# Gates, second norm and gate logits moved into the stages ahead of them, in an early-fusion transformer block

### What is the reference?

```python
x_norm = _ln(x, ln_w, ln_b)
qkv = x_norm @ Wqkv + bqkv
params = (silu(x @ Wb1) @ Wb2).reshape(B, L, H, 5)
# sem_amp, ctx_amp: sigmoid of params 0, 2; sem_phase, ctx_phase: tanh of 1, 3 times pi
interference = tanh(sem_amp * ctx_amp * cos(sem_phase - ctx_phase)) * temp
gate = sigmoid(interference)
kv_gated = einsum('blhd,blhe->blhde', k_f, v_f) * (1.0 + gate)[..., None, None]
...                      # causal sums, per-head norm of out_num / den
x = x + attn_out @ Wproj + bproj
...
x2 = norm of x           # the "second norm": mean and deviation of each row
logits = x2 @ gate_w + gate_b      # 8 columns; a ninth, x2 @ v_w + v_b
# the two largest logits of a row choose its experts; rows are then sorted by expert
```

### What does the change do?

The gates are computed in two parts: the first six pairs (18 tiles) while the products of the last two pairs run, the last two pairs' at the start of the attention pipeline. The second norm moves from VectorE to ScalarE and is done per pair inside the pipeline, as are its square root and reciprocal; the transposes (two tiles or one at a time, a "group", in the free part of bank 6) and logits (bank 7) follow inside it, one group per two steps, with 14 steps behind the last unit instead of 4. The stores of the first six pairs are issued ahead of the transfers of `w2` and `w1`, those of the last two behind them. `x2`, `x2T` and the logits get other places in SBUF.

```diff
 @block.sync
+            for i in range(PAIRS - 2):
+                store_rows(i)
             sp.wait_ge(s["scores_done"], UNITS)
             sp.dma_start(w2, a["w2"]).then_inc(s["w2_in"], 16)
 ...
             sp.dma_start(w1, a["w1"]).then_inc(s["w1_in"], 16)
-            with sp.Fori(0, PAIRS // 2) as it:
-                for w in range(2):
-                    i = it * 2 + w
-                    sp.wait_ge(s["x2_ready"], i + 1)
-                    sp.dma_start(x2d[:, ds(3 * i, 3), :], x2[:, w]).then_inc(s[f"x2_stored{w}"], 16)
+            for i in range(PAIRS - 2, PAIRS):
+                store_rows(i)
 @block.gpsimd
-            pool.wait_ge(s["gates_ready"], 1)
             for i in range(PAIRS):
+                pool.wait_ge(s["gates_ready"], 1 if i < PAIRS - 2 else 2)
 @block.scalar
+            def gate_amplitudes(part):
+                act.wait_ge(s["par_taken"], 1 + (EARLY, SLOTS)[part])
+                at = GATES[part]
+                for k in range(4):
+                    last = A.activation(gt[:, k, at], pv[:, at, k], ACT.Tanh, scale=0.5 if k % 2 == 0 else 1.0)
+                last.then_inc(s["gate_tanh"], 1)
+            def gate_phases(part):
+                act.wait_ge(s["phase_ready"], part + 1)
+                A.activation(gt[:, 3, GATES[part]], gt[:, 1, GATES[part]], ACT.Sin, scale=HALF_PI).then_inc(s["sin_ready"], 1)
+            def gate_values(part):
+                act.wait_ge(s["inter_ready"], part + 1)
+                A.activation(gt[:, 1, GATES[part]], gt[:, 0, GATES[part]], ACT.Tanh, scale=0.25).then_inc(s["inter_tanh"], 1)
+                act.wait_ge(s["inter_tanh"], part + 1)
+                A.activation(gt[:, 2, GATES[part]], gt[:, 1, GATES[part]], ACT.Tanh, scale=temp[:, 1:2]).then_inc(s["gate_ready"], 1)
 ...
+                    if c == 1 and final:          # in take_products of the last pair
+                        gate_values(0)
+            gate_amplitudes(0)
             take_products(PAIRS - 2, 0)
             ...
+            gate_phases(0)
             take_products(PAIRS - 1, 1, final=True)
+            gate_amplitudes(1)
             ...
             image_score_copy(0)
+            gate_phases(1)
 ...
+            def token_norm(i, k):
+                n = 3 * i + k
+                act.wait_ge(s["scale2_ready"], i + 1)
+                if i >= 2 and k == 0:
+                    act.wait_ge(s[f"x2_stored{i % 2}"], 16 * (i // 2))
+                    act.wait_ge(s["x2T_psum"], 2 * i - 2)
+                A.activation(x2[:, i % 2, k], h[:, n, :], ACT.Identity, scale=ln[:, 1, n:n + 1], bias=ln[:, 2, n:n + 1]).then_inc(s["x2_ready"], 1)
+            def token_copy(g):
+                act.wait_ge(s["x2T_psum"], g + 1)
+                if g >= 1:
+                    act.wait_ge(s["logit_psum"], g)
+                wide = 256 * (2 - g % 2)
+                A.activation(x2T[0:DH, :, :].rearrange("p u n -> p (u n)")[:, 0:wide], bank[6][0:DH, 0:wide], ACT.Copy).then_inc(s["x2T_taken"], 1)
-            for step in range(UNITS + 3):
+            for step in range(UNITS + 13):
                 # even steps: wide_scales, image_score_copy, then
+                    if step >= 14:
+                        token_copy(m - 7)
                     # squares, then
+                    if step % 4 == 0 and 12 <= step < 12 + 4 * PAIRS:
+                        token_norm(step // 4 - 3, 2)
                 # odd steps: image_score_copy, then
+                    if step == 1:
+                        gate_values(1)
                     # deviations, then
+                    if step % 4 == 1 and 9 <= step < 9 + 4 * PAIRS:
+                        token_deviations(step // 4 - 2)
                     # masked_queries, image_keys, then
+                    if step % 4 == 3 and 11 <= step < 11 + 4 * PAIRS:
+                        for j in range(2):
+                            token_norm(step // 4 - 2, j)
 @block.tensor
             def head_sums(q):
+                if q >= 6:
+                    pe.wait_ge(s["x2T_taken"], q - 5)
             def project_text(q):
+                if q >= 6:
+                    pe.wait_ge(s["logit_taken"], q - 5)
+            def token_transposes(g):
+                pe.wait_ge(s["dev_ready"], min(g + 6, B))
+                if g >= 1:
+                    pe.wait_ge(s["x2T_taken"], g)
+                for j in range(2 - g % 2):
+                    n = 3 * (g // 2) + 2 * (g % 2) + j
+                    pe.wait_ge(s["x2_ready"], n + 1)
+                    for f in range(2):
+                        last = nc.tensor.transpose(bank[6][0:DH, 256 * j + 128 * f:256 * j + 128 * (f + 1)],
+                                                   x2[:, g // 2 % 2, n % 3, DH * f:DH * (f + 1)], C("ident"))
+                last.then_inc(s["x2T_psum"], 1)
+            def logits(g):
+                pe.wait_ge(s["x2T_taken"], g + 1)
+                pe.wait_ge(s["text_res"], min(g + 5, B))
+                if g >= 1:
+                    pe.wait_ge(s["logit_taken"], g)
+                for j in range(2 - g % 2):
+                    at = bank[7][:, D + (NE + 1) * j:D + (NE + 1) * (j + 1)]
+                    nc.tensor.matmul(at, x2T[0:DH, j, 0:128], gw[0:DH, 0, :], start=True, stop=False)
+                    last = nc.tensor.matmul(at, x2T[0:DH + 1, j, 128:256], gw[0:DH + 1, 1, :], start=False, stop=True)
+                last.then_inc(s["logit_psum"], 1)
-            for step in range(UNITS + 4):
+            for step in range(UNITS + 14):
                 # even steps: scores, spread, then
+                    if step >= 14:
+                        token_transposes(m - 7)
                 # odd steps: scores, then, ahead of project_text, project_images and head_sums
+                    if step >= 15:
+                        logits(m - 7)
 @block.vector
+            # phase_differences, interferences and gate_factors: the gates' steps of before, on GATES[part]
             finish_products(PAIRS - 2, 0)
+            phase_differences(0)
             finish_products(PAIRS - 1, 1, final=True)   # with interferences(0) ahead of its qk_finish
             ...
             masked_scores(0)
+            gate_factors(0)
             image_values(0)
+            phase_differences(1)
-            for step in range(UNITS + 5):
+            for step in range(UNITS + 15):
+                # after masked_scores: interferences(1) at step 1, gate_factors(1) at step 2
+                # even steps, last:
+                    if step >= 16:
+                        take_logits(m - 8)
+                    if step % 4 == 2 and 10 <= step < 10 + 4 * PAIRS:
+                        token_scales(step // 4 - 2)
+                if step == UNITS + 8:
+                    dve.wait_ge(s["logit_taken"], 12)
+                    best(0, EARLY)
```

More of the change, by code:

```diff
@@ L173, in early_fusion_block @@
         zeroed = rat[0]
+        x2 = carve_r(128, 6 * D).rearrange("p (u s n) -> p u s n", u=2, s=3)
+        x2T = carve_r(DH + 1, 512).rearrange("p (u n) -> p u n", u=2)
         qm = carve_r(DH, 2 * 2 * 2 * 2 * NT).rearrange("p (w f s k n) -> p w f s k n", w=2, f=2, s=2, k=2)
@@ L238, in early_fusion_block @@
         spec = sb("spec", [128, 4, D])
[L239 to L242, removed]
+        tail2 = (NE + 2) * W1C
+        lg = within(arena1, tail2, 128, SLOTS * (NE + 1)).rearrange("p (s n) -> p s n", s=SLOTS)
+        m8 = within(arena1, tail2 + SLOTS * 9, 128, SLOTS * 8).rearrange("p (s n) -> p s n", s=SLOTS)
+        ix = within(arena1, tail2 + SLOTS * 17, 128, SLOTS * 8).bitcast(U32).rearrange("p (s n) -> p s n", s=SLOTS)
         ixf = sb("ixf", [128, 2, SLOTS])
@@ L310, in _, with store_rows @@
             sp.dma_start(xwin, a["xwin"]).then_inc(s["windows_in"], 16)
+            x2d = x2_rows.rearrange("(s p) n -> p s n", p=128)
+            def store_rows(i):
+                sp.wait_ge(s["x2_ready"], 3 * (i + 1))
+                sp.dma_start(x2d[:, 3 * i:3 * i + 3, :], x2[:, i % 2]).then_inc(s[f"x2_stored{i % 2}"], 16)
+            for i in range(PAIRS - 2):
+                store_rows(i)
             sp.wait_ge(s["scores_done"], UNITS)
@@ L319, in _ @@
             sp.dma_start(w1, a["w1"]).then_inc(s["w1_in"], 16)
-            for w in range(2):
-                sp.sem_inc(s[f"x2_stored{w}"], 16)
-            x2d = x2_rows.rearrange("(s p) n -> p s n", p=128)
-            with sp.Fori(0, PAIRS // 2) as it:
-                for w in range(2):
-                    i = it * 2 + w
-                    sp.wait_ge(s["x2_ready"], i + 1)
-                    sp.dma_start(x2d[:, ds(3 * i, 3), :], x2[:, w]).then_inc(s[f"x2_stored{w}"], 16)
+            for i in range(PAIRS - 2, PAIRS):
+                store_rows(i)
             sp.wait_ge(s["recurrence_done"], 1)
@@ L408, in _ @@
             for w in range(2):
-                pool.wait_ge(s[f"x2_stored{w}"], 16 + 8 * PAIRS)
+                pool.wait_ge(s[f"x2_stored{w}"], 8 * PAIRS)
             pool.wait_ge(s["lists_ready"], 1)
@@ L484, in rows_take @@
```

(156 more changed lines are left out.)

5 lines of the change are left out of this document (removed).

### What does the profiler show before the change?

How to read it: one execution, slowest core, us unless ns; L and a number is a source line. 1 busy time by engine, 2 the same in 40 slices (tenths; PEclk the granted TensorE clock), 3 DMA queues, 4 the chain that set the end, 5 groups by cost and what they waited for, 6 DMA issues and landing times.

```text
span 660.4 us, 12643 instructions
## 1 busy us (share of the span) xinstructions
PE 543.9 (82%) x4042; PEld 456.9 (69%) x4043; DVE 374.4 (57%) x1083; ACT 290.5 (44%) x704; POOL 143.6 (22%) x132
## 2 busy tenths in 40 slices
PE   0999988999966888888468796999999999999900
PEld 0978965555634666666367475999999999999900
DVE  3396894444444677877525882554566345455416
ACT  0011215575774444443122101776677666776600
POOL 0032521101000000000000002334344444443240
PEclk9996997999985999999755696999999999999965
DMA  7730000000000000002952001011112111111166
GB/s 197 307 161 1 0 1 0 1 0 0 0 1 0 2 1 2 2 2 104 377 214 71 0 1 31 26 48 42 42 47 41 48 42 42 47 42 42 31 180 199
DMA packets 21879, 39.59 MB, mean 60 GB/s; under 512 B 5790, under 2 KB 18852, under 8 KB 21280
## 3 DMA queue, kind: packets, MB, share of 16 engines
q1 hardware_dynamic: 15364, 28.08, 12.4%
q0 software_dynamic: 4608, 9.44, 4.9%
q10 hardware_dynamic: 1870, 1.61, 1.1%
HBM read 29.99 MB, written 9.11 MB: 59 GB/s over the span
## 4 chain that ended last, share of the span: by engine, by line
PE 62%; DVE 17%; ACT 6%; issue 6%; DMA 5%; ACTq 1%; POOL 1%; DVEq 0%; SPq 0%; POOLq 0%
PE bank L1011 16%; PE scores_ps L985 5%; PE bank L985 5%; PE bank L749 5%; DVE arena L1187 4%; PE scores_ps L989 3%; PE bank L989 3%; PE scores_ps L816 3%; PE scores_ps L757 3%; PE bank L663 2%; DMA x_rows<-vx 2%; DVE h L1600 2%; PE bank L966 2%; DVE rows L1068 2%; PE bank L688 2%
## 5 line engine op out<-in xcount | busy, mean ns | idle before, releaser
L1011 PE MATMUL bank<-arena,vx 128*128 x576 | 106.2, 334 | 0.0
L1011 PEld LDWEIGHTS bank<-arena,vx 128*128 128x128 f32 x576 | 92.3, 190 | 5.7
L620 ACT ACTIVATE arena<-arena 128x1158 f32 x48 | 56.0, 1169 | 60.5 <-ACT vx L632 34.4
L413 POOL DMA_INDIRECT rows<-x_rows,place_c x48 | 46.9, 977 | 128.1 <-DVE place_c L1417 113.8
L424 POOL DMA_INDIRECT planes<-place_a,place_c x48 | 47.8, 995 | 119.7 <-ACT place_a L650 119.7
L1590 DVE TENSOR_TENSOR place_a<-bank,place_a 128x192 f32<-128x192 f32 x48 | 17.2, 358 | 79.4 <-PE bank L1011 65.2
L632 ACT ACTIVATE vx<-scores_ps,arena 128x128 f32<-128x128 f32 x144 | 39.8, 375 | 25.5 <-PE scores_ps L989 25.2
L632 ACT ACTIVATE vx<-bank,arena 128x128 f32<-128x128 f32 x144 | 39.8, 375 | 15.7 <-PE bank L989 15.7
L816 PE MATMUL scores_ps<-rows,arena 32*128 32x256 f32 x192 | 24.7, 458 | 20.4 <-ACT arena L549 12.8
L1187 DVE TENSOR_TENSOR arena<-scores_ps,cst 128x876 f32<-128x876 f32 x32 | 34.2, 1069 | 10.9 <-PE scores_ps L820 9.1
L985 PE MATMUL scores_ps<-vx,arena 128*128 128x128 f32 x288 | 37.3, 281 | 0.0
(11 more groups left out here) (298 smaller groups left out, 1183.8 us busy)
## 6 DMA issues: line engine op xcount, KB each, us to landing
arena<-in_w_dram SPq DMA_DIRECT2D x1, 4632.0 KB, 15.0
arena<-in_w_dram SPq DMA_DIRECT2D x1, 4608.0 KB, 13.9
arena<-in_xwin_dram SPq DMA_DIRECT2D x1, 3888.0 KB
arena<-in_wpatch_dram SPq DMA_DIRECT2D x5, 729.0 KB
arena<-planes SPq DMA_DIRECT2D x4, 768.0 KB, 9.4
x_rows<-vx SPq DMA_DIRECT2D x8, 288.0 KB, 2.3
out_dram<-h SPq DMA_DIRECT2D x2, 768.0 KB
cst<-in_consts_dram SPq DMA_DIRECT2D x1, 1045.5 KB, 5.7
```

What stands on the lines that cost most here:

```text
L413: pool.indirect_dma_start(out=xg[:, t % AHEAD, :], out_offset=None, in_=x2_rows, in_offset=bass.IndirectOffsetOnAxis(ap=from_row[:, t:t + ...
L620: A.activation(w1s[:, w, :], w1[:, ds(e * W1C, W1C)], ACT.Copy).then_inc(s["w1_copied"], 1)
L1011: last = nc.tensor.matmul(bank[5 + w][:, 0:D], hT[:, w, 128 * c:128 * (c + 1)], w2[:, c, ds(e0 * D, D)], start=c == 0, stop=c == FC - 1)
```

### How long did it take before?

| | before |
|---|---|
| median of 3 runs | 661.57 us (658.05 to 662.12) |
| the profiled execution, its own time | 662.21 us |
| its span in the profile | 660.4 us |
| mean granted TensorE clock | 0.902 |
| PE busy | 543.9 us (82%) |
| DVE busy | 374.4 us (57%) |
| ACT busy | 290.5 us (44%) |
| POOL busy | 143.6 us (22%) |

### What was predicted before the run?

Bounds: the serial tail, TensorE busiest in the attention pipeline, and its 5.67 us idle for the gates. Sum as written: 661.6 - 31 + 5 - 3 = 624.6, plus 7 us reserve, forecast 632 us, range 622 to 644.

### Did it help?

Change in run time: -2.7%.

| | before | after |
|---|---|---|
| median | 661.85 us (658.05 to 662.18) | 642.75 us (641.09 to 645.47) |
| ratio | | 0.9733, 95% interval 0.9690 to 0.9777 |
| the profiled execution, its own time | 662.21 us | 642.25 us |
| its span | 660.4 us | 640.2 us |
| mean granted TensorE clock | 0.902 | 0.912 |

The account below looks back on a forecast made before the run.

Parts of the forecast that it names:

- the serial tail: Norms, queued store, transposes and short products from 325 to 367 us; most removed, last choices at 336 to 337 us, -31 us.
- tail and drain together: Behind the last image residual (323.4 us before): estimated 13 us left, ending at 336 to 337 against 367.4, -31 us.
- reserve of 7: 7 us added for drain turns waiting for each other at half clock and a pipeline growing more than its averages say.
- the 11.11 us piece of the chain: In the serial tail, a store queued behind the weight transfer; no norm would wait for the last stores any more.
- the pipeline: Attention pipeline: three tiles added per 14 us period, 1.2 us per period showing over four and a half periods, +5 us.
- the gates: Between the stages: stall and tanh shrink by some 6 us, 3 of about 5.5 us added ScalarE work shows, net -3 us.
- the stall: TensorE idle 5.67 us between the stages for the gates; with 2.52 us of tanh ahead, to shrink by some 6 us.

### Why the time fell by 19 us and not by 30

**What made it faster: the serial tail.** The old kernel normed, stored, transposed and multiplied 24 tiles behind the attention pipeline, 44.3 us from the last image residual to the last choice of experts. With all but the last groups done inside the pipeline that stretch is 15.3 us: -29.0 us. The forecast for tail and drain together was -31 us, less a reserve of 7. How much of it was the store that waited behind the weight transfer was measured with the old kernel, only its w1 transfer issued behind the stores: 653.75 us, and a tail of 38.1 us. So the store was 6.2 us of the 29.0, and the moved work 22.8 us. The forecast read the 11.11 us piece of the chain as if all of it could be taken away; part of the norms and transposes went on beneath it. It made no difference to the sum, which counted the new tail from its own pieces.

**The sum was added up wrongly.** The prediction put the old time, the tail, the pipeline and the gates as 661.6 - 31 + 5 - 3 and wrote 624.6 us; the terms give 632.6. With the reserve of 7 us it should have read 639.6, not 632. That slip alone is 7.6 us of the 10.75 us between the forecast and the measured 642.75 us. The remaining 3.15 us lie in the terms below, and they partly cancel.

**The failed step: the gates.** The change computes the gates of six pairs inside the products stage, to shorten the stall behind it. The prediction took 6 us off for the stall and let only 3 of 5.5 us of ScalarE work, now among the products, show: -3 us net. The stall shrank as forecast, by 5.9 us (20.92 to 14.98). But all of the added work showed, and more: the products stage in front grew by 6.4 us (20.09 to 26.51), with 5.6 us more of ScalarE's time in it. So the term was +0.5 us. How much of the 6.4 us was ScalarE's work and how much the clock can be told from a kernel with the same products stage, in which only TensorE's transposes and logit products of 12 tiles, later in the pipeline, were left out. In its profile the clock stayed at 1.00, and the stretch took 24.69 us:

```profile
169.47:194.16 24.69, 19.48 (x89) 11.70 (x88) 10.78 (x37) 18.68 (x46) 1.41 (x1) 1.00 0.00 1
```

(The columns are the window, its length, the busy time of TensorE, its weight loads, VectorE, ScalarE and GpSimd, the granted clock, the DMA share and GB/s.) So 4.6 us come from ScalarE's work in the loop, and the other 1.8 us go with the lower clock. The turn behind took 17.36 us instead of 15.42; that is no part of the gates' price, as the old kernel with only its stores moved took 17.36 us there too, at a clock of 0.67, against 0.84 in the kernel before.

Here is ScalarE in the middle of the last products of the changed kernel, and TensorE behind it (timeline: start, duration, instruction, idle before and releaser):

```profile
177.46 2.38 PE L782 MATMUL bank<-place_c,arena 96*128 96x320 f32 x8
...
179.84 1.28 ACT L501 ACT_TABLE_LOAD   x1
181.13 0.38 ACT L501 ACTIVATE place_a<-place_a 128x216 f32<-128x216 f32 x1
181.53 1.28 ACT L514 ACT_TABLE_LOAD   x1
...
183.99 2.47 PE L782 MATMUL bank<-place_c,arena 96*128 96x320 f32 x4 [3.06 <-DVE arena L1197]
```

The sine and its two table loads stand ahead of the tanh that the products need, TensorE idles 3.06 us for it, and then does four matmuls in the time of eight: it has gone from 2.4 GHz to 1.2 GHz (granted clock 0.50 from 184 to 187 us). The granted clock over the products' last stretch is 0.87 here, and 1.00 with the gates put back in one piece. ScalarE's 44% busy share said nothing of that; in this stage it is part of the loop. With the gates put back in one piece and the rest of the change kept, the kernel took 641.62 us, against 642.75 us: no gain from that half of the change, and no loss that the intervals can tell. The Trainium skill, "ScalarE: Activation LUTs", section "What ACT_TABLE_LOAD costs", gives 1283 ns for the load and as much again and more for a drain, 2.66 us for a switch. The trace agrees on the load (1.28 us) and shows no drain: the sine starts 0.01 us behind it. By the measurement a switch here costs 1.28 us.

**The pipeline, right in size, and only partly explained.** The forecast was 1.2 us more per pair's turn, since TensorE gets work that its idle time can't all absorb, +5 us in all. Measured: +4.9 us over five turns, and 1.29 us per turn once the added groups fill it (13.99 to 15.28 us). TensorE was busy 2.0 us more per turn, inside the forecast's 1.8 to 2.4 us. With TensorE's transposes and logit products left out for 12 tiles (their copies, norms and waits kept) the turn was 14.53 us. So TensorE's work itself is 0.75 us of the 1.29. The other 0.53 us come from what was added on ScalarE and VectorE and from the waits between them, where the prediction saw only room; moving VectorE's copy of the logits ahead of its residual got back 0.15 us (15.13 us a turn). Which of the rest it is stays open: it was not taken apart further, and the 14.53 us are from a single run.

**The drain, a term that had no line of its own.** The forecast let the old drain stand as it was and counted new turns behind it. In fact the stretch from the last masked queries to the last image residual grew from 25.4 to 31.0 us, because the new products stand inside it. Two single changes show of what: with the logit products of the last groups put in another bank and behind the projections it was 28.2 us (kernel 640.3 us, an interval that overlaps the changed kernel's), and with 13 filler matmuls that keep the clock at 1.00 it was 28.2 us too (kernel 638.13 us). Each takes back 2.8 us, the size of half the growth; both together were not tried, so whether they add is open. Nor is all that the filler takes back growth, as the old drain's last projections ran at a clock of 0.50 too. With only VectorE's copy of the logits moved ahead of its residual the stretch was 29.4 us (kernel 640.75 us). The reserve of 7 us in the forecast covered this term by luck of size, under the right name: "turns in the drain that wait for each other at half clock". Tail and drain together were forecast at -31 + 7 = -24 us, and measured at -29.0 + 5.6 = -23.4 us.

On the clock the Trainium skill, "TensorE: Matmul & The Clock Gate", section "Loop structure matters more than you think", says that whether matmuls stay at full clock is decided by the loop around them. The trace agrees: the same products took 1.48 us in the drain's loop, and 0.75 us once the loop held filler.

**The front, not forecast and not explained.** 3.7 us of the 20.2 us between the two profiles lie before the first norm of the products stage, in code that is the same. Over the eight profiles of this study the mark stands at 98.7 and 100.0 us in the two kernels with the old code, and between 95.95 and 98.26 us in the six with the new. It varies by 1.3 and 2.3 us between profiles of kernels whose front is the same; whether the change has a share in the rest stays open. No term of the forecast stood for these 3.7 us, so they hide as much of its misses.

### What carries over to other kernels?

Moving a serial tail under a pipeline pays by the length of the tail, less what the fuller pipeline and its drain take back: here 29.0 against 10.5 us. Look first for what needs no move: issuing the weight transfer behind the stores alone made the tail 6.2 us shorter. Give the drain its own term: there each added product stands on the chain, at whatever clock the idle engine is left with; order the chain's own products first, and try a few filler matmuls. Before you move work of a "44% busy" engine into an earlier stage, look at that engine in that stage: here the sine between two table loads held the loop up for its full length (3.06 us of TensorE), and in four of five profiles the matmul clock fell on top.

### What did the runs show of the hardware?

- Thirteen added matmuls without a use made the kernel faster: 638.13 us against 642.75 us (ratios to the kernel before 0.9661 and 0.9733, intervals 0.9630 to 0.9691 and 0.9690 to 0.9777, which just touch). The stretch that they stand in, from the last masked queries to the last choices, fell from 46.3 to 42.9 us. The granted clock from 323 to 333 us was 1.00 with them and 0.51 without, with TensorE busy 7.52 and 7.35 of 10 us.
- The clock does not fall in each execution alike. In five profiles with the split gates the end of the products stage took 24.7 us (clock 1.00), and 26.5, 26.5, 27.1 and 27.4 us (clock 0.83 to 0.87), though TensorE had idled the same 3.05 to 3.06 us ahead of it in each; without the split it was 20.1 us in all three profiles.
- The stretch behind it was 14.97 to 14.99 us in all five. The turn after that varied again, whatever the gates: 15.40 to 17.36 us over the eight profiles, at a granted clock of 0.84 down to 0.67.
- A table load on ScalarE took 1.28 us, and the sine behind it began 0.01 us after its end.
